# A GNN layer pair on one core: key and tail loads split over the queues, a later first scatter, one vector operand in PSUM, a norm by centring

## The chip, the cores and the metric

The kernel runs on one core of a Trainium2 chip. The metric is the time of one execution on the device in microseconds (us). The kernel before was timed three times.

## The reference, cut to what matters

There are 100,000 nodes with 64 features each, 25,000 edges sorted by destination, and everything is fp32.

```python
h = maximum(layernorm(x), 0)
# attention over edges (rows = src, cols = dst), 4 heads of 16
q, k, v = h[src] @ Wq, h[dst] @ Wk, h[dst] @ Wv
e = exp(clip(sum_head(q * k), -10, 10))
x = x + segment_sum(e * v, src) / (segment_sum(e, src) + 1e-8)
h = maximum(layernorm(x), 0)
# two sage layers; mean over the edges that arrive at a node
g = maximum(mean(h[src] by dst) @ W1l + b1 + h @ W1r, 0)
x = x + mean(g[src] by dst) @ W2l + b2 + g @ W2r      # g[src] is recomputed per edge
```

## The kernel before, in words

The edges lie as 128 partitions x 196 columns and are worked off in 49 rounds of four columns (512 edges). Nodes are worked off densely, 2048 a chunk (128 partitions x 16 rows) or 1024 a unit (128 x 8 rows); the last chunk is a tail of 106 partitions, and it is chunk 0 in the order of work. POOL (the GpSimd queue) does every access by index: an indirect DMA gathers 128 rows of a table, or adds 128 rows into one (line 452 gathers, line 463 adds, in helpers that all stages share). Its order is written out by hand. `scatter` waits for the sums of its round (`sums_ready`), for the landing of the scatter before it (`scattered`), and in the first two stages for the row numbers (`row_ready`).

1. **Start.** POOL fills constants and masks (lines 432 to 446). SP loads the source and destination keys (lines 305 to 310), each as one copy of 127 partitions and one of the last partition, then ten weights (317), then stores 49 pieces of zeros over the table `att_sums` (323). VectorE (DVE) waits for both keys and the masks and makes `x_rows`, the list by which POOL gathers (586).
2. **Attention, 49 rounds.** POOL gathers the rows of x of both ends of four edge columns (8 gathers a round), DVE takes statistics, ScalarE (ACT) norms, TensorE (PE) transposes and multiplies, DVE makes scores and weighted values. `compare(b)` (618 to 623) finds which edges of the round have the same key: four `scalar_tensor_tensor` over 128, 256, 384 and 512 columns with `key_row` and the mask `upto`, both in SBUF. PE multiplies values with this matrix (965), ACT copies the sums (839), POOL adds them into `att_sums` (four scatters a round).
3. **Sage, 49 rounds.** POOL gathers four times from `att_sums` (516), then adds the sums of three rounds earlier into `agg_sums` (`LEAD` is 3, line 518). A gather batch reuses the buffer of four rounds earlier and waits for `he_ready` of that round. DVE waits for the batch and for the chunk of x and of `att_sums` that SP has loaded, and does for the edges (256 elements) and the nodes (1024 elements) of the round: add 1e-8, reciprocal, multiply (752, 754), add x (756, 758), statistics, `compare`, then `shift_e` (766), and the row numbers. All operands of the multiplications and additions are in SBUF. ACT makes `h_e` and `cat_e` (907, 913) as Relu(scale * x + shift), so it waits for `shift_e`. SP stores the chunk of x1.
4. **Out.** POOL gathers 30 batches from `agg_sums` ahead, then for 49 rounds adds into `out` and gathers two columns, and at the end adds 74 units of 256 KB (550). PE, ACT and DVE run 98 node units through two layers beside it.

Of the kernel before, what the change touches and what calls it, by code (L numbers as in the profile page):

```python
# [5 lines left out]
N, E, D, HEADS, HID = 100000, 25000, 64, 4, 128  # L6
# [6 lines left out]
PAD_KEY = N + TILES * P  # L13
TABLE = -(-(PAD_KEY + 1) // (ROUNDS * P // 4)) * (ROUNDS * P // 4)
# [6 lines left out]
TAIL = (N - FULL * CHUNK) // ROWS  # L21
NB = 4
# [5 lines left out]
assert COLS == ROUNDS * TILES and FULL + 1 == ROUNDS and FULL * CHUNK + TAIL * ROWS == N  # L28
# [33 lines left out]
def gnn_kernel(nc, x, src, dst, Wq, Wk, Wv, W1l, b1, W1r, W2l, b2, W2r, out):  # L62
# [5 lines left out]
    with ctx:  # L68
        def sb(name, shape, dt=fp32):
            return ctx.enter_context(nc.sbuf_tensor(name, shape, dt))  # L70
# [15 lines left out]
        x1_dram = nc.dram_tensor("x1_dram", [N, D], fp32).ap()  # L86
# [6 lines left out]
        zeros = work[:, :]  # L93
        eps = sb("eps", [P, 1])
# [87 lines left out]
        shift_e = sb("shift_e", [P, 2, TILES])  # L182
# [10 lines left out]
        h_pair = gT[1][:].rearrange("p (j e d) -> p j e d", e=2, d=D)  # L193
# [7 lines left out]
        x1_e = [sb("x1_e", [P, TILES, D]), q_sb]  # L201
# [17 lines left out]
        CATT, G = bank[:, 0:2, :], [bank[:, 2, :], bank[:, 3, :]]  # L219
        MSG, LAST_SUMS, Y = bank[:, 4, :], bank[:, 5, :], [bank[:, 6, :], bank[:, 7, :]]  # L220
# [3 lines left out]
        s_plain = sem("masks_filled")  # L224
# [22 lines left out]
        shift_e_ready, he_ready = sem("shift_e_ready"), sem("h_edge_ready")  # L247
# [11 lines left out]
        def chunk_of(t):  # L259
            return t[0:FULL * CHUNK, :].rearrange("(c p r) w -> c p (r w)", p=P, r=ROWS), \  # L260
                t[FULL * CHUNK:N, :].rearrange("(p r) w -> p (r w)", r=ROWS)

# [40 lines left out]
        def _(sp):  # L303
            last = E - (P - 1) * COLS
            for key, given in ((src_key, src), (dst_key, dst)):
                flat = key[:].rearrange("p a b -> p (a b)")
                if key is src_key:
                    sp.wait_ge(s_fill, 2)
                sp.dma_start(flat[0:P - 1, :], given[0:(P - 1) * COLS].rearrange("(p c) -> p c", c=COLS)).then_inc(s_keys, 16)
                sp.dma_start(flat[P - 1:P, 0:last], given[(P - 1) * COLS:E].rearrange("(p c) -> p c", p=1)).then_inc(s_keys, 16)  # L310
# [42 lines left out]
            att_chunks, att_t = chunk_of(att_sums)  # L353
            x1_chunks, x1_t = chunk_of(x1_dram)

            def chunk_rows(tile, c):
                return tile[0:P if c else TAIL].rearrange("p r w -> p (r w)")

            def load_x(c):
                sp.dma_start(chunk_rows(xb[c % NB], c), x_chunks[c - 1] if c else x_t).then_inc(loaded[c % NB], 16)  # L360

            def load_sums(c):
                sp.dma_start(chunk_rows(tb[c % NB], c), att_chunks[c - 1] if c else att_t).then_inc(loaded[c % NB], 16)
# [7 lines left out]
            for c in range(ROUNDS):  # L371
                if c + NB - 1 < ROUNDS:
                    if c:
                        sp.wait_ge(stored[(c - 1) % NB], ((c - 1) // NB + 1) * 16)
                    load_x(c + NB - 1)
                    load_sums(c + NB - 1)
                sp.wait_ge(x1_ready, c + 1)
                sp.dma_start(x1_chunks[c - 1] if c else x1_t, chunk_rows(xb[c % NB], c)).then_inc(stored[c % NB], 16)
# [51 lines left out]
        def _(pool):  # L430
# [133 lines left out]
        def _(dve):  # L564
# [16 lines left out]
            dve.wait_ge(s_keys, 64)  # L581
# [7 lines left out]

            V.tensor_copy(cnt_inv[:], src_key[:])  # L590
# [23 lines left out]
            def compare(b):  # L614
                dve.wait_ge(key_row_in[b % 2], 16 * (b // 2 + 1))
                if b >= 2:
# [32 lines left out]
            def statistics(of, n, negative=False):  # L649
                deviations(of, n, negative)  # L650
                V.tensor_tensor(ssq[:, 0:n], ssq2[:, 0:n], diff[:, 0:n], ALU.add).then_inc(ssq_ready, 1)

# [85 lines left out]
            for i in range(ROUNDS):  # L738
                n, b = i % NB, SAGE + i
                sums_e, sums_n = att_got[n], tb[n]  # L740
                dve.wait_ge(got_att[n], (i // NB + 1) * 64)
                e_sum = mark(V.tensor_scalar(z_inv[:], sums_e[:, :, D:W], 1e-8, None, ALU.add))
                dve.wait_ge(loaded[n], (i // NB + 1) * 32)
# [5 lines left out]
                dve.wait_ge(v_step, e_inv)  # L749
                if i >= 2:  # L750
                    dve.wait_ge(kept_h, i - 1)
                e_mul = mark(V.tensor_tensor(by_head(x1_e[i % 2][:]), by_head(sums_e[:, :, 0:D]), bcast(z_inv[:], HD), ALU.mult))
                dve.wait_ge(v_step, n_inv)
                n_mul = mark(V.tensor_tensor(by_head(sums_n[:, :, 0:D]), by_head(sums_n[:, :, 0:D]), bcast(zn[:], HD), ALU.mult))
                dve.wait_ge(v_step, e_mul)
                e_add = mark(V.tensor_tensor(x1_e[i % 2][:], x1_e[i % 2][:], edge[:, i], ALU.add))
                dve.wait_ge(v_step, n_mul)
                V.tensor_tensor(xb[n], xb[n], sums_n[:, :, 0:D], ALU.add).then_inc(x1_ready, 1)
                dve.wait_ge(v_step, e_add)
                dve.wait_ge(rstd_ready, b)  # L760
                deviations(x1_e[i % 2][:], TILES, True)
                link(V.scalar_tensor_tensor(out=ssq[:, 0:TILES], in0=ssq2[:, 0:TILES], scalar=D * EPS, in1=diff[:, 0:TILES], op0=ALU.add, op1=ALU.add))
                V.tensor_tensor(ssq[:, TILES:2 * TILES], ssq[:, 0:TILES], cnt_sq[:, i, :], ALU.mult).then_inc(ssq_ready, 1)
                compare(b)
                dve.wait_ge(rstd_ready, b + 1)
                V.scalar_tensor_tensor(out=shift_e[:], in0=mean2[:, 0:TILES].unsqueeze(1).broadcast_to([P, 2, TILES]), scalar=0.5,
                                       in1=rstd[:, 0:2 * TILES].rearrange("p (a t) -> p a t", a=2),
                                       op0=ALU.mult, op1=ALU.mult).then_inc(shift_e_ready, 1)
                target(b)
# [49 lines left out]
        def _(act):  # L819
# [20 lines left out]

            A.preload_act_table_set("natural_log_exp_and_others")
# [58 lines left out]
            for i in range(ROUNDS):  # L900
                b = SAGE + i
                rsqrt(2 * TILES, b, 0.0)
                act.wait_ge(shift_e_ready, i + 1)
                if i >= 2:
                    act.wait_ge(sum_done, b - 1)
                for j in range(TILES):
                    ins = A.activation(h_e[i % 2][:, j, :], x1_e[i % 2][:, j, :], ACT.Relu, bias=shift_e[:, 1, j:j + 1],  # L907
                                       scale=rstd[:, TILES + j:TILES + j + 1])
                ins.then_inc(he_ready, 1)
                if i + 2 < ROUNDS:  # L910
                    load_key_row(b + 2)
                for j in range(TILES):
                    ins = A.activation(cat_e[:, i, j, 1, :], x1_e[i % 2][:, j, :], ACT.Relu, bias=shift_e[:, 0, j:j + 1], scale=rstd[:, j:j + 1])
                ins.then_inc(kept_h, 1)
                copy_sums(b, SUMS[b % 2], D)
# [224 lines left out]
```

## Time and profile before

| | us |
|---|---|
| three runs, median (lowest, highest) | 2374.13 (2372.23, 2375.22) |
| profiled execution | 2379.48 |
| its span | 2377.7 |
| busy in it: POOL / PE / DVE / ACT | 1853.1 / 1450.4 / 1166.5 / 1082.2 |
| mean granted clock of TensorE | 0.776 |

The profile is of one execution. The span is from its first instruction to its last event; 1.8 us of the execution lie outside it. POOL's busy time leaves out the issue of its DMAs, which the timeline shows as 0.30 us of idle time before each one. "Releaser" is the event for which an engine was waiting.

### The profile page before, as it was taken

How to read it: one execution, taken by the hardware profiler on the slowest of the kernel's cores; microseconds unless marked ns; L12 is line 12 of the kernel's file. 1: busy time of each engine (PE TensorE's matmuls, PEld its weight loads, DVE VectorE, ACT ScalarE, POOL GpSimd, SP SyncE). 2: the span in 40 equal slices, each digit the busy share in tenths (PEclk: the TensorE clock that was granted, in tenths of full speed). 3: DMA queues.
4: the chain of work that ended last, by engine and by line, in shares of the span. 5: the costliest groups of instructions: out<-in, count | busy, mean ns of one | idle time of the engine just before them, and what ended most of it. 6: DMA issues, size and time to landing. Idle time of an engine off the chain costs nothing. (4 is left out here: it accounts for less than half of the span.)

```text
span 2377.7 us, 29913 instructions
## 1 busy us (share of the span) xinstructions
PE 1450.4 (61%) x8164; PEld 1124.5 (47%) x8164; DVE 1166.5 (49%) x5383; ACT 1082.2 (46%) x2993; POOL 1853.1 (78%) x1462
## 2 busy tenths in 40 slices
PE   2466666666666653333333333349998899888884
PEld 1344454444444442332323233236787777776563
DVE  4365545565665645555554555524543433443441
ACT  3457552222222212222222222249976666666993
POOL 6778877777777776888888888867778878776787
PEclk9778777888898875555555555569999999999997
DMA  8944444444444446756656566456655555555799
GB/s 296 342 96 107 93 93 95 99 112 98 105 106 98 106 103 161 199 151 156 169 154 170 148 164 157 101 110 182 169 112 100 92 94 100 95 94 90 127 233 146
DMA packets 312686, 322.33 MB, mean 136 GB/s; under 512 B 210908, under 2 KB 215266, under 8 KB 312520
## 3 DMA queue, kind: packets, MB, share of 16 engines
q1 hardware_dynamic: 177560, 229.28, 29.4%
q0 software_dynamic: 120416, 65.25, 25.1%
q10 hardware_dynamic: 14544, 25.90, 3.5%
q8 instruction: 67, 1.10, 0.2%
q14 instruction: 99, 0.81, 0.1%
HBM read 175.46 MB, written 144.82 MB: 135 GB/s over the span
## 5 line engine op out<-in xcount | busy, mean ns | idle before, releaser
L965 PE MATMUL bank<-h_e,same 128*128 128x64 f32 x1960 | 345.7, 354 | 445.1 <-ACT h_e L907 443.4
L965 PEld LDWEIGHTS bank<-h_e,same 128*128 128x128 f32 x1960 | 332.3, 266 | 454.4 <-ACT h_e L907 452.6
L452 POOL DMA_INDIRECT got<-in_x,x_rows x352 | 341.3, 970 | 116.3 <-issue 100.6
L463 POOL DMA_INDIRECT agg_sums<-sums,dst_row x196 | 337.6, 1722 | 78.7 <-issue 59.2
L463 POOL DMA_INDIRECT out<-sums,dst_row x196 | 311.3, 1588 | 90.2 <-issue 89.6
L463 POOL DMA_INDIRECT att_sums<-sums,sum_row x196 | 313.9, 1601 | 68.7 <-issue 58.3
L1062 PE MATMUL bank<-catT,w 128*128 128x512 f32 x490 | 267.0, 628 | 55.4 <-ACT catT L927 53.1
L939 ACT ACTIVATE area<-area,shift,rstd 128x64 f32<-128x64 f32 x784 | 269.3, 429 | 0.5 <-DVE shift L776 0.5
L1075 PEld LDWEIGHTS bank<-w2r,gT 128*128 128x128 f32 x1568 | 209.6, 196 | 91.9 <-issue 69.5
L452 POOL DMA_INDIRECT got<-att_sums,src_key x196 | 201.5, 1028 | 62.1 <-issue 54.9
L839 ACT COPY sums<-bank 128x256 f32<-128x256 f32 (+1 forms) x147 | 55.4, 377 | 422.5 <-PE bank L965 320.3
L452 POOL DMA_INDIRECT big<-agg_sums,src_key x196 | 189.5, 967 | 63.8 <-issue 57.8
L1007 PE MATMUL bank<-big 128*128 128x391 bf16 x392 | 147.7, 377 | 130.3 <-DVE big L702 127.3
L776 DVE SCALAR_TENSOR_TENSOR shift<-mean,rstd 128x8 f32<-128x8 f32 x98 | 16.5, 169 | 405.0 <-ACT rstd L833 400.6
L1075 PE MATMUL bank<-w2r,gT 128*128 128x64 f32 x1568 | 203.7, 274 | 0.0
L620 DVE SCALAR_TENSOR_TENSOR same<-key_row,keys_f,upto 128x128 f32<-128x128 f32 (+3 forms) x392 | 193.2, 549 | 7.2 <-DMA key_row<-key_dram 7.2
L921 ACT ACTIVATE gT<-bank,b1c 128x512 f32<-128x512 f32 x245 | 168.9, 689 | 36.6 <-PE bank L1062 33.4
L965 PE MATMUL bank<-vals,same 128*128 128x68 f32 x980 | 141.6, 309 | 63.5 <-DVE vals L670 63.4
L636 DVE BATCH_NORM_STATS2 stats<-got 128x6 f32<-128x64 f32 x352 | 48.8, 210 | 253.2 <-DMA got<-in_x,x_rows 253.2
L993 PE MATMUL bank<-big 128*128 128x392 bf16 x392 | 104.6, 446 | 111.7 <-ACT big L870 80.3
L965 PEld LDWEIGHTS bank<-vals,same 128*128 128x128 f32 x980 | 134.6, 221 | 72.9 <-DVE vals L670 72.9
L927 ACT COPY catT<-bank 128x512 f32<-128x512 f32 x245 | 141.2, 576 | 56.8 <-PE bank L1044 56.4
(137 smaller groups left out, 2771.0 us busy)
## 6 DMA issues: line engine op xcount, KB each, us to landing
att_sums<-work SPq DMA_DIRECT2D x49, 552.5 KB
area<-att_sums SPq DMA_DIRECT2D x48, 544.0 KB, 5.3
agg_sums<-work SPq DMA_DIRECT2D x49, 520.0 KB, 2.9
key_row<-key_dram ACTq DMA_DIRECT2D x98, 256.0 KB, 4.8
area<-x_dram SPq DMA_DIRECT2D x97, 256.0 KB, 4.4
area<-agg_sums SPq DMA_DIRECT2D x97, 256.0 KB, 4.9
area<-in_x SPq DMA_DIRECT2D x48, 512.0 KB, 4.1
x_dram<-area SPq DMA_DIRECT2D x48, 512.0 KB, 2.8
```

Source lines behind the costliest of these rows:

```text
L452: pool.indirect_dma_start(out=to, out_offset=None, in_=table, in_offset=bass.IndirectOffsetOnAxis(ap=row, axis=0)).then_inc(s, 16)
L463: pool.indirect_dma_start(out=table, out_offset=bass.IndirectOffsetOnAxis(ap=row_of(j), axis=0), in_=values[:, j, :], in_offset=None, comp ...
L620: ins = V.scalar_tensor_tensor(out=same[b % 2][:, pieces(j):pieces(j + 1)], in0=key_row[b % 2][:, 0:w], scalar=keys_f[:, b, j:j + 1], in1= ...
L839: A.copy(sums[b % NB][:, 0:TILES * width], of[:, 0:TILES * width]).then_inc(sums_ready, 1)
L921: A.activation(gT[g % 2][:], G[g % 2], ACT.Relu, bias=b1c[:, 0:1]).then_inc(g_ready, 1)
L927: A.copy(catT[g % 2][:], CATT[:, g % 2, :]).then_inc(catT_copied, 1)
L939: ins = A.activation(cat[s % NB][:, r, 1, :], xa[s % NX][:, r, :], ACT.Relu, bias=shift[:, r:r + 1], scale=rstd[:, r:r + 1])
L965: ins = T.matmul(to[:, i * width:(i + 1) * width], same[b % 2][:, pieces(j) + i * P:pieces(j) + (i + 1) * P], values[:, j, :], start=(j == ...
L993: ins = T.matmul(HIST[:, h, 0:HI + 1], low[i % 2][:, t, h * P:(h + 1) * P], high[i % 2][:, t, :], start=(c == 0), stop=(c == COLS - 1))
L1007: T.matmul(HIST[:, c % 2, 0:HI], one, hist_hi[:, h, :], start=(h == 0), stop=False)
L1062: T.matmul(G[g % 2], w1[:], catT[g % 2][:], start=True, stop=True).then_inc(g_done, 1)
L1075: ins = T.matmul(to[:, o:o + D], gT[g % 2][:, t * P:(t + 1) * P], w2r[:], start=not direct, stop=not direct or (q == 1 and t == 3))
```

## The change

1. The keys are each loaded by three copies, of 112, 15 and 1 partitions, the source's by SP as before, the destination's by ACT's queue, ahead of its table load.
2. The tail chunk of x is loaded by copies of 96 and 10 partitions. The tail chunks of `att_sums` and `x1_dram` are loaded and stored as whole chunks of 128 partitions; `x1_dram` gets as many rows as the tables.
3. In sage POOL adds the sums of four rounds earlier (`NB` is 4) instead of three: five batches are gathered before the first scatter, and four scatters follow the last gather instead of three.
4. `upto` is copied into a PSUM bank once, and `compare` reads it there, in attention and in sage. In sage the products of lines 752 and 754 are written to PSUM, and the additions of 756 and 758 read them there.
5. In sage DVE subtracts the mean (`centre`, 256 elements, both inputs in SBUF) before `compare`, into a free buffer; `shift_e` and its wait for `rstd_ready` are gone, and ACT's Relu takes a scale alone. The wait for `kept_h` moves from before the multiplication to before `centre`.

```diff
+WHOLE = P - 16
+TAIL_WHOLE = TAIL // 16 * 16
...
-        x1_dram = nc.dram_tensor("x1_dram", [N, D], fp32).ap()
+        x1_dram = nc.dram_tensor("x1_dram", [TABLE, D], fp32).ap()
...
+        UPTO, N_ATT, E_ATT = bank[:, 0, :], bank[:, 2:4, :].rearrange("p a (r d) -> p (a r) d", d=D), bank[:, 6, 0:TILES * D].rearrange("p (t d) -> p t d", d=D)
...
+            flat = src_key[:].rearrange("p a b -> p (a b)")
+            sp.wait_ge(s_fill, 1)
+            for a, z in ((0, WHOLE), (WHOLE, P - 1)):
+                sp.dma_start(flat[a:z, :], src[a * COLS:z * COLS].rearrange("(p c) -> p c", c=COLS)).then_inc(s_keys, 16)
+            sp.dma_start(flat[P - 1:P, 0:last], src[(P - 1) * COLS:E].rearrange("(p c) -> p c", p=1)).then_inc(s_keys, 16)
...
+                if c == 0:
+                    for a, z in ((0, TAIL_WHOLE), (TAIL_WHOLE, TAIL)):
+                        sp.dma_start(flat(xb[0][a:z]), x_t[a:z, :]).then_inc(loaded[0], 16)
...
-                if i >= LEAD:
-                    scatter_agg(i - LEAD)
-            for i in range(ROUNDS - LEAD, ROUNDS):
+                if i >= NB:
+                    scatter_agg(i - NB)
+            for i in range(ROUNDS - NB, ROUNDS):
                 scatter_agg(i)
...
+            V.tensor_copy(UPTO, upto[:]).then_inc(s_upto, 1)
...
-                                                 scalar=keys_f[:, b, j:j + 1], in1=upto[:, (TILES - 1 - j) * P:],
+                                                 scalar=keys_f[:, b, j:j + 1], in1=UPTO[:, (TILES - 1 - j) * P:],
...
+            def centre(of, to, n):
+                return V.scalar_tensor_tensor(out=to, in0=bcast(mean2[:, 0:n], D), scalar=-0.5, in1=of, op0=ALU.mult, op1=ALU.add)
...
+                e_mul = mark(V.tensor_tensor(by_head(E_ATT), by_head(sums_e[:, :, 0:D]), bcast(z_inv[:], HD), ALU.mult))
+                dve.wait_ge(v_step, n_inv)
+                n_mul = mark(V.tensor_tensor(by_head(N_ATT), by_head(sums_n[:, :, 0:D]), bcast(zn[:], HD), ALU.mult))
+                dve.wait_ge(v_step, e_mul)
+                e_add = mark(V.tensor_tensor(x1_e[:], E_ATT, edge[:, i], ALU.add))
+                dve.wait_ge(v_step, n_mul)
+                V.tensor_tensor(xb[n], xb[n], N_ATT, ALU.add).then_inc(x1_ready, 1)
...
+                centre(x1_e[:], x_mid[i % 2], TILES).then_inc(xm_ready, 1)
                 compare(b)
-                dve.wait_ge(rstd_ready, b + 1)
-                V.scalar_tensor_tensor(out=shift_e[:], in0=mean2[:, 0:TILES].unsqueeze(1).broadcast_to([P, 2, TILES]), scalar=0.5,
...
+            act.wait_ge(s_fill, 2)
+            for a, z in ((0, WHOLE), (WHOLE, P - 1)):
+                A.dma_start(flat[a:z, :], dst[a * COLS:z * COLS].rearrange("(p c) -> p c", c=COLS)).then_inc(s_keys, 16)
+            A.dma_start(flat[P - 1:P, 0:last], dst[(P - 1) * COLS:E].rearrange("(p c) -> p c", p=1)).then_inc(s_keys, 16)
...
-                    ins = A.activation(h_e[i % 2][:, j, :], x1_e[i % 2][:, j, :], ACT.Relu, bias=shift_e[:, 1, j:j + 1],
-                                       scale=rstd[:, TILES + j:TILES + j + 1])
+                    ins = A.activation(h_e[i % 2][:, j, :], x_mid[i % 2][:, j, :], ACT.Relu, scale=rstd[:, TILES + j:TILES + j + 1])
```

## Rows read from the trace of the kernel before

**Rows 1.** Busy by stage: attention, sage, out; stretch, us, PE, PEld, DVE, ACT, POOL, PEclk, DMA, GB/s.

```profile
14.23:898.79 884.56, 536.59 (x2750) 374.30 (x2750) 480.83 (x2238) 310.19 (x934) 694.05 (x588) 0.83 0.52 131
898.79:1577.70 678.91, 221.90 (x980) 212.69 (x980) 367.20 (x1462) 179.93 (x559) 539.03 (x393) 0.50 0.60 155
1577.70:2233.08 655.38, 599.71 (x3899) 469.05 (x3900) 271.25 (x1427) 495.02 (x1251) 500.82 (x393) 0.97 0.56 113
```

**Rows 2.** Groups of POOL's instructions by line: busy us, mean ns, idle before.

```profile
L463 POOL DMA_INDIRECT agg_sums<-sums,dst_row x196 | 337.6, 1722 | 78.7 <-issue 59.2 <-DMA agg_sums<-sums,dst_row 10.5 <-ACT sums L839 8.9
L463 POOL DMA_INDIRECT att_sums<-sums,sum_row x196 | 313.9, 1601 | 68.7 <-issue 58.3 <-DMA att_sums<-sums,sum_row 8.5 <-DVE sum_row L632 2.0
L463 POOL DMA_INDIRECT out<-sums,dst_row x196 | 311.3, 1588 | 90.2 <-issue 89.6 <-DMA big<-agg_sums,src_key 0.3 <-DMA out<-sums,dst_row 0.3
L452 POOL DMA_INDIRECT got<-att_sums,src_key x196 | 201.5, 1028 | 62.1 <-issue 54.9 <-DVE dst_row L632 3.4 <-DMA att_sums<-sums,sum_row 2.6
L452 POOL DMA_INDIRECT big<-agg_sums,src_key x196 | 189.5, 967 | 63.8 <-issue 57.8 <-DMA big<-agg_sums,src_key 4.2 <-DMA agg_sums<-sums,dst_row 1.8
```

**Rows 3.** Timeline of sage, DVE's long products and additions and POOL's starts inside them.

```profile
914.37 1.21 DVE L754 TENSOR_TENSOR area<-area,zn 128x1024 f32<-128x1024 f32 x1
915.12 1.28 POOL L452 DMA_INDIRECT got<-att_sums,src_key  x1 [0.31 <-issue]
915.84 1.22 DVE L758 TENSOR_TENSOR area<-area 128x1024 f32<-128x1024 f32 x1
916.70 1.17 POOL L452 DMA_INDIRECT got<-att_sums,src_key  x1 [0.30 <-issue]
...
1497.88 2.27 POOL L463 DMA_INDIRECT agg_sums<-sums,dst_row  x1 [0.30 <-issue]
...
1525.69 2.29 POOL L463 DMA_INDIRECT agg_sums<-sums,dst_row  x1 [0.30 <-issue]
```

**Rows 4.** Timeline of sage, POOL's first and last start inside `compare`, with the last's instruction.

```profile
933.93 1.88 POOL L463 DMA_INDIRECT agg_sums<-sums,dst_row  x1 [0.30 <-issue]
...
1542.01 0.48 DVE L620 SCALAR_TENSOR_TENSOR same<-key_row,keys_f,upto 128x256 f32<-128x256 f32 x1
1542.17 1.75 POOL L463 DMA_INDIRECT agg_sums<-sums,dst_row  x1 [0.30 <-issue]
```

**Rows 5.** Timeline of attention, POOL's first and last start inside line 702, with the first's instruction.

```profile
384.16 0.62 DVE L702 SCALAR_TENSOR_TENSOR big<-big,hi_f,bank 128x391 f32<-128x391 f32 x1
384.54 1.57 POOL L463 DMA_INDIRECT att_sums<-sums,sum_row  x1 [0.30 <-issue]
...
863.78 1.56 POOL L463 DMA_INDIRECT att_sums<-sums,sum_row  x1 [0.30 <-issue]
```

**Rows 6.** DVE's groups of one form: 256 elements, without and with a PSUM operand.

```profile
L659 DVE TENSOR_TENSOR qk<-bank,q_sb 128x256 f32<-128x256 f32 x49 | 20.7, 422 | 51.5 <-ACT q_sb L860 51.5
L756 DVE TENSOR_TENSOR x_e<-x_e,big 128x256 f32<-128x256 f32 x25 | 10.5, 419 | 0.0
```

**Rows 7.** The start: packets from 3.2 to 9.2 us, then timeline rows.

```profile
DMA packets 176, 0.14 MB, mean 23 GB/s; under 512 B 3, under 2 KB 176, under 8 KB 176
...
4.40 0.53 POOL L445 TENSOR_SCALAR_AFFINE_SELECT upto<-upto 128x128 f32<-128x128 f32 x1
12.66 0.36 DVE L586 TENSOR_SCALAR x_rows<-src_key 128x196 int32<-128x196 int32 x1 [9.34 <-DMA dst_key<-in_dst]
14.23 1.27 POOL L452 DMA_INDIRECT got<-in_x,x_rows  x1 [9.30 <-DVE x_rows L586]
```

**Rows 8.** Timeline of sage's first round: DVE's wait for the tail chunk, POOL's for sums.

```profile
913.25 0.34 DVE L744 TENSOR_SCALAR zn<-area 128x64 f32<-128x64 f32 x1 [3.37 <-DMA area<-att_sums]
...
927.72 1.63 POOL L463 DMA_INDIRECT agg_sums<-sums,dst_row  x1 [8.60 <-ACT sums L839]
```

**Rows 9.** Timeline of sage's end: the last of POOL's rounds of scatters.

```profile
1568.74 1.56 POOL L463 DMA_INDIRECT agg_sums<-sums,dst_row  x1 [2.48 <-DMA agg_sums<-sums,dst_row]
```

**Rows 10.** Busy early in the out stage, columns as in rows 1.

```profile
1600.00:1700.00 100.00, 97.79 (x566) 65.27 (x564) 48.98 (x289) 98.71 (x268) 75.61 (x81) 1.00 0.67 180
```

More of the change, by code:

```diff
@@ L27 @@
 ZA = TABLE * D // (ROUNDS * P)
-assert COLS == ROUNDS * TILES and FULL + 1 == ROUNDS and FULL * CHUNK + TAIL * ROWS == N
+assert COLS == ROUNDS * TILES and FULL + 1 == ROUNDS and FULL * CHUNK + TAIL * ROWS == N and (FULL + 1) * CHUNK <= TABLE
 assert TABLE * W % (ROUNDS * P) == 0 == TABLE * D % (ROUNDS * P)
@@ L93, in gnn_kernel @@
         zeros = work[:, :]
+        mid = work[:, 0:R8 * D].rearrange("p (r d) -> p r d", d=D)
         eps = sb("eps", [P, 1])
@@ L192, in gnn_kernel @@
         gT = two(sb, "gT", [P, 4 * P])
-        h_pair = gT[1][:].rearrange("p (j e d) -> p j e d", e=2, d=D)
+        h_mid, h_pair = (t[:].rearrange("p (j e d) -> p j e d", e=2, d=D) for t in gT)
+        x_mid = [t[:, :, 0, :] for t in (h_mid, h_pair)]
         hT = catT[0]
@@ L352, in _, with flat @@
             x_chunks, x_t = chunk_of(x)
[L353 to L357, printed above, removed]
+            att_chunks, x1_chunks = all_chunks_of(att_sums), all_chunks_of(x1_dram)
+            def flat(tile):
+                return tile.rearrange("p r w -> p (r w)")
             def load_x(c):
-                sp.dma_start(chunk_rows(xb[c % NB], c), x_chunks[c - 1] if c else x_t).then_inc(loaded[c % NB], 16)
+                if c == 0:
+                    for a, z in ((0, TAIL_WHOLE), (TAIL_WHOLE, TAIL)):
+                        sp.dma_start(flat(xb[0][a:z]), x_t[a:z, :]).then_inc(loaded[0], 16)
+                else:
+                    sp.dma_start(flat(xb[c % NB]), x_chunks[c - 1]).then_inc(loaded[c % NB], 16)
             def load_sums(c):
-                sp.dma_start(chunk_rows(tb[c % NB], c), att_chunks[c - 1] if c else att_t).then_inc(loaded[c % NB], 16)
+                sp.dma_start(flat(tb[c % NB]), att_chunks[c - 1 if c else FULL]).then_inc(loaded[c % NB], 16)
             sp.wait_ge(s_ones, 4)
@@ L377, in _ @@
                 sp.wait_ge(x1_ready, c + 1)
-                sp.dma_start(x1_chunks[c - 1] if c else x1_t, chunk_rows(xb[c % NB], c)).then_inc(stored[c % NB], 16)
+                sp.dma_start(x1_chunks[c - 1 if c else FULL], flat(xb[c % NB])).then_inc(stored[c % NB], 16)
             for n in range(NB):
@@ L651, in statistics, with scaled @@
                 V.tensor_tensor(ssq[:, 0:n], ssq2[:, 0:n], diff[:, 0:n], ALU.add).then_inc(ssq_ready, 1)
+            def centre(of, to, n):
+                return V.scalar_tensor_tensor(out=to, in0=bcast(mean2[:, 0:n], D), scalar=-0.5, in1=of, op0=ALU.mult, op1=ALU.add)
+            def scaled(of, to, n):
+                return V.scalar_tensor_tensor(out=to, in0=of, scalar=0.0, in1=bcast(rstd[:, 0:n], D), op0=ALU.max, op1=ALU.mult)
             def by_head(t):
@@ L742, in _ @@
                 e_sum = mark(V.tensor_scalar(z_inv[:], sums_e[:, :, D:W], 1e-8, None, ALU.add))
-                dve.wait_ge(loaded[n], (i // NB + 1) * 32)
+                dve.wait_ge(loaded[n], (i // NB + 1) * 32 + (16 if n == 0 else 0))
                 n_sum = mark(V.tensor_scalar(zn[:], sums_n[:, :, D:W], 1e-8, None, ALU.add))
@@ L750, in _ @@
+                V.tensor_tensor(xb[n], xb[n], N_ATT, ALU.add).then_inc(x1_ready, 1)
+                dve.wait_ge(v_step, e_add)
+                dve.wait_ge(rstd_ready, b)
+                deviations(x1_e[:], TILES)
+                link(V.scalar_tensor_tensor(out=ssq[:, 0:TILES], in0=ssq2[:, 0:TILES], scalar=D * EPS, in1=diff[:, 0:TILES], op0=ALU.add, op1=ALU.add))
+                V.tensor_tensor(ssq[:, TILES:2 * TILES], ssq[:, 0:TILES], cnt_sq[:, i, :], ALU.mult).then_inc(ssq_ready, 1)
                 if i >= 2:
@@ L912, in _ @@
                 for j in range(TILES):
-                    ins = A.activation(cat_e[:, i, j, 1, :], x1_e[i % 2][:, j, :], ACT.Relu, bias=shift_e[:, 0, j:j + 1], scale=rstd[:, j:j + 1])
+                    ins = A.activation(cat_e[:, i, j, 1, :], x_mid[i % 2][:, j, :], ACT.Relu, scale=rstd[:, j:j + 1])
                 ins.then_inc(kept_h, 1)
```

37 lines of the change are left out of this document (11 added, 26 removed).

## The prediction

> **What bounds the kernel now.** I read the busy times by stage first. POOL is not the busiest engine on paper: in attention it is busy 694 of 885 us, in sage 539 of 679 [rows 1]. But each of its instructions is preceded by 0.30 us of issue that isn't counted. With it, 588 instructions in attention make 694 + 176 = 870 of 885 us, and 393 in sage 539 + 118 = 657 of 679. POOL hardly rests, and what it waits for outside issue is short [rows 2]. So two kinds of things are worth time in these stages: the length of a POOL instruction, and POOL's few real gaps. DVE, ACT and PE have room there, PE even at a granted clock of 0.50, the 1.2 GHz level, throughout sage [rows 1]. In the out stage POOL is busy 501 us in 393 instructions, 619 of 655 us with issue [rows 1], and nothing of its work changes, so I let it move up as a block.
>
> Then I compared POOL's instructions of one kind between stages. A scatter of 256 values a partition takes 1722 ns in sage and 1588 in out, a gather 1028 and 967 [rows 2]. Over 196 of each that is 26.3 + 12.0 = 38.3 us which sage's POOL loses inside its instructions. The timeline says where. A gather normally takes 0.94, a scatter 1.55 to 1.57. Those that start inside a long DVE instruction with both inputs in SBUF are longer by about what is left of it: the scatter at 1525.69 takes 2.29, and 25 starts lie in the additions (first at 916.70), longer by 0.72 on average, 18 us together. 17 lie in the products of line 754 (915.12 to 1497.88), longer by 0.41, 7 us [rows 3]. 43 are held by `compare`, from that at 933.93 to that at 1542.17, 13 us [rows 4]. The counter-example carries the forecast: line 702 is of the same operation as `compare` but reads one input from PSUM. 73 starts of POOL fall inside it, and they are longer by 0.02 on average: 1.57 in the first, 1.56 in the last [rows 5].
>
> **Sage's rounds.** The additions and `compare` lose their second SBUF input, so they should behave as line 702. By my count of starts that is 18 + 13 = 31 us of some 41 in all (additions, products, `compare`, and 3 in smaller ones), so of the 38.3 between the stages about three quarters, 29 us. Two things give some back. The products keep two SBUF inputs and only write to PSUM, and `centre` is a new instruction of 256 elements with two SBUF inputs, some 0.42 us long [rows 6], where POOL begins its first gather. A start every fourth round held by 0.2 is 3 us. I take **26 us**. The ends: 12, if the starts that the additions now catch move into the products, and 36, if hardly any start is held.
>
> The trace shows no instruction with two SBUF inputs and a PSUM output. The Trainium skill (SBUF — State Buffer, SBUF: two separate sides) says that an instruction of DVE with two SBUF inputs takes a read and write port pair that it shares with GpSimd for its whole length, against GpSimd work that reads SBUF. By that rule the products' output in PSUM frees nothing and 7 us stay; without it up to 7 more would go. The sum goes without them.
>
> Does a PSUM operand make DVE slower? 256 elements take 422 ns with one and 419 without [rows 6], so 0. The opposite would be covered: DVE is busy 367 of sage's 679 us [rows 1], 7.5 in a round of 13.5. `centre` replaces `shift_e`, about 0.25 us more a round, under the same cover.
>
> **Attention.** `compare` is the only changed instruction. POOL's scatters take 1601 ns against 1588 in out, 2.6 us over 196 [rows 2], and out has small losses of its own. I take **4 us**, between 0 (phases move and other DVE work catches the starts) and 7. The copy of `upto` to PSUM, one instruction, comes after POOL's list is made and while DVE has no batch yet; without that cover it would be 0.5 us.
>
> **The start.** Both key copies of 127 partitions drain one behind the other at 23 GB/s [rows 7]: 2 x 97 KB take 8.5 us. DVE waits for them 9.34 us until 12.66, POOL until 14.23; the masks are done at 4.93 [rows 7]. If the keys land by then, DVE starts 7.7 us earlier. A small DMA's landing takes about 2.5 us [rows 9], and the last copy should be issued near 2.5 us, so 5.0 to 5.6. **7 us**, between 0 (still one engine's rate) and 7.7. SP's ten weights and the zeros follow earlier, since two copies leave its queue; ACT's three issues stand in front of a table load that nobody waits for. POOL's first scatter waits for the zeros, but 80 gathers of 1.27 us, 102 us, lie before it, and the zeros move up too.
>
> The trace has no copy of 112 rows, so only the bounds are the trace's. The Trainium skill (DMA: Bandwidth & Descriptors, Why a DMA increments its semaphore by 16 and not by 1) says that a copy uses the largest number of engines up to 16 that divides its outermost dimension: 1 for 127, 16 for 112, 15 for 15. By that rule it is the full 7; by issue from two queues alone, with one engine's rate for each copy, some 4.
>
> **Sage's edges.** POOL has gathered four batches by 919.1 and then waits 8.60 us for the first sums [rows 8]. The fifth batch puts 4 x (0.967 + 0.30) = 5.1 us of work there. The sums come earlier too: DVE waited 3.37 us more for the tail chunk [rows 8], now loaded by 128 partitions, and `h_e` no longer waits for `compare`, about 1 us. 927.7 - 4.4 = 923.3 is before 924.2, when the fifth batch is done, so the wait should go: 8.3 (5.1 if only the batch fills it). At the end it costs: each round of scatters waits for the landing of the one before, 2.48 us where no gathers lie between [rows 9], and there is one more such round. 8.3 - 2.5 = **5.8 us**, between 2.6 and 8.3. What is late next in the steady state is nothing: the sums of a round are ready a round before POOL now asks for them, and `copy_sums`, which waits for the scatter of four rounds before, finds it landed.
>
> **The sum.** 26 + 4 + 7 + 5.8 = 42.8, about 43 us. The profiled execution took 2379.5 (span 2377.7, 1.8 around it), so 2336.5 by its own time. It lies 5.3 above the median of the runs, and 2374.1 - 43 = **2331 us** is my number.
>
> **Rivals.** *A: the holds move.* POOL's starts and DVE's chain are tied, because DVE starts when the last gather has landed. Without holds by additions, the third scatter of the round may fall into the products each time, and the first gather into `centre`. For it: the products already catch 17 starts. Against it: 49 rounds have many phases. Sage's rounds then give 9 instead of 26: 2348. (The rule of the Trainium skill, SBUF — State Buffer, that two SBUF inputs take the shared pair would leave both instructions able to hold POOL.)
>
> *B: part of it doesn't do what it says.* The keys still come at one engine's rate (-7) or the first scatter still waits some us (-3): 2335 to 2341, inside the range.
>
> *C: slower.* In the out stage's first 100 us PE is busy 97.8 us, at full clock [rows 10]; in sage the clock is 0.50 while PE is busy a third of the time [rows 1]. If the clock stays at its lower level well into out, PE's work there takes up to twice as long. POOL's 30 batches of gathers hide it for about 25 us of delay. At half speed for a time t PE falls back by t/2. It decides against the change when t/2 is over 43 + 25, that is, when the clock stays low for 136 us; at 200 us the time is 2374 - 43 + 75 = 2406. Against it: PE's work in sage hardly changes, and the clock was high soon after 1600 us.
>
> **How the numbers follow.** Forecast 0.68, A 0.17, B 0.10, C 0.05. All low ends together are 0 + 0 + 2.6 + 12 = 15 us, all high ends 36 + 7 + 7.7 + 8.3 = 59. They won't all meet; I take 2315 below and, to take in A with a little less from the other terms, 2354 above. About 0.2% (5 us) is what a measurement of this kernel can tell from no change. Faster by more: 0.92 (forecast, B, nearly all of A). Within: 0.03, the rest of A with everything else at its low end. Slower: 0.05 (C).
>
> **What would show it.** First gather at about 7.2 us instead of 14.23. In sage no POOL instruction of over 2.1 us that begins inside line 758's or `compare`'s successor, scatters near 1.62 and gathers near 0.98 on average. No wait for sums before the first sage scatter, and four rounds instead of three with landing waits behind the last gather. A sage stage of about 647 us instead of 679, an out stage of the same 655. The forecast is wrong if starts inside the additions or `compare` are still held, if the products hold a start in most rounds (A), or if a shorter sage reappears as POOL idle time in out.

## The result, and the profile after

| | before | after |
|---|---|---|
| median of the runs on one chip (lowest, highest) | 2374.68 (2372.23, 2385.98), 4 runs | 2332.09 (2327.18, 2334.85), 4 runs |
| ratio of the times | | 0.983 [0.9806, 0.9854] |
| profiled execution | 2379.48 | 2327.18 |
| its span | 2377.7 | 2325.5 |

The change takes 42.6 us off the median; 43 were forecast, and 2331 us. The two profiled executions lie further apart, 52.2 us of span, since that of before was 4.8 above its median and that of after 4.9 below. So the stages below add up to 52.2 and not to 42.6. What makes runs of one kernel differ by such amounts was not looked into.

The busy times of after by stage (attention, sage, out; columns as in rows 1):

```profile
6.62:886.28 879.66, 537.21 (x2750) 373.75 (x2750) 480.30 (x2239) 310.10 (x934) 690.03 (x589) 0.83 0.54 131
886.28:1523.08 636.80, 220.50 (x980) 212.71 (x980) 378.91 (x1462) 149.13 (x559) 506.89 (x392) 0.50 0.63 165
1523.08:2180.33 657.25, 599.40 (x3892) 468.22 (x3892) 270.15 (x1421) 494.02 (x1248) 501.66 (x392) 0.97 0.57 113
```

Against [rows 1], attention is 4.9 us shorter, sage 42.1 shorter, out 1.9 longer. The first gather comes 7.6 earlier, the 74 additions at the end take 0.5 longer: 7.6 + 4.9 + 42.1 - 1.9 - 0.5 = 52.2. Nearly all of it lies where the forecast put it, and PE's granted clock is what it was in every stage.

POOL's groups, line for line with [rows 2]:

```profile
L474 POOL DMA_INDIRECT agg_sums<-sums,dst_row x196 | 316.0, 1612 | 68.6 <-issue 58.6 <-DMA agg_sums<-sums,dst_row 7.6 <-DVE dst_row L645 2.5
L474 POOL DMA_INDIRECT att_sums<-sums,sum_row x196 | 309.9, 1581 | 67.9 <-issue 59.8 <-DMA att_sums<-sums,sum_row 8.0
L474 POOL DMA_INDIRECT out<-sums,dst_row x196 | 311.4, 1589 | 91.0 <-issue 89.5 <-DMA out<-sums,dst_row 0.9 <-ACT sums L855 0.3
L463 POOL DMA_INDIRECT got<-att_sums,src_key x196 | 190.9, 974 | 62.0 <-issue 55.5 <-DMA att_sums<-sums,sum_row 2.5 <-DMA agg_sums<-sums,dst_row 1.8
```

Sage's scatters went from 1722 to 1612 ns, its gathers from 1028 to 974: 196 x (0.110 + 0.054) = 32.2 us, of 38.3 that could go. Attention's scatters went from 1601 to 1581, 3.9 us. In sage, what POOL waits beyond its issue fell from 20.5 to 10.4 us. So 32 of sage's 42 us are the length of instructions, and 10 are waits.

The timeline of after in sage: two of DVE's additions (line 775, one input in PSUM) and one of its products (line 771, both inputs in SBUF, output in PSUM), each followed by the POOL instruction that starts inside it.

```profile
1045.59 1.21 DVE L775 TENSOR_TENSOR area<-area,bank 128x1024 f32<-128x1024 f32 x1
1045.93 1.55 POOL L474 DMA_INDIRECT agg_sums<-sums,dst_row  x1 [0.30 <-issue]
...
1058.33 1.21 DVE L775 TENSOR_TENSOR area<-area,bank 128x1024 f32<-128x1024 f32 x1
1058.68 1.57 POOL L474 DMA_INDIRECT agg_sums<-sums,dst_row  x1 [0.30 <-issue]
...
942.64 1.22 DVE L771 TENSOR_TENSOR bank<-area,zn 128x1024 f32<-128x1024 f32 x1
943.09 2.19 POOL L474 DMA_INDIRECT agg_sums<-sums,dst_row  x1 [0.30 <-issue]
```

From here on one rule counts the starts: those with more than 0.2 us of the DVE instruction still ahead, and held means more than 0.1 us longer than the normal 1.55 (scatter) or 0.94 (gather). By it before had 26 held by the additions (19.2 us), 43 by `compare` (13.3) and 14 by the products of line 754 (6.8); the prediction's counts are the same within one for the additions and `compare`, and 17 for the products. In after the additions hold nothing any more: 15 starts lie in them, 0.04 us longer on average, and 57 lie in sage's `compare`, 0.02 longer. The products still hold. The scatter of 943.09 starts 0.77 us before the product ends, and is 0.64 longer than its normal 1.55. 14 starts lie in line 771, all of them scatters, and all are held, 5.4 us together.

The start and the first and last rounds of sage, from the timeline:

```profile
4.41 0.54 POOL L456 TENSOR_SCALAR_AFFINE_SELECT upto<-upto 128x128 f32<-128x128 f32 x1
5.05 0.36 DVE L597 TENSOR_SCALAR x_rows<-src_key 128x196 int32<-128x196 int32 x1 [1.74 <-POOL upto L456]
6.62 1.27 POOL L463 DMA_INDIRECT got<-in_x,x_rows  x1 [1.68 <-DVE x_rows L597]
6.90 0.69 DVE L601 COPY bank<-upto 128x512 f32<-128x512 f32 x1
...
911.69 1.83 POOL L474 DMA_INDIRECT agg_sums<-sums,dst_row  x1 [0.31 <-issue]
...
1485.16 1.55 POOL L474 DMA_INDIRECT agg_sums<-sums,dst_row  x1 [2.48 <-DVE dst_row L645]
1494.85 1.55 POOL L474 DMA_INDIRECT agg_sums<-sums,dst_row  x1 [2.56 <-DMA agg_sums<-sums,dst_row]
```

DVE now waits for the masks and no more for the keys. The first scatter of sage follows the gathers with issue time alone, where it waited 8.60 us [rows 8]. At the end there are four rounds of scatters with a landing wait, of 2.48 to 2.56.

### The profile page after: what moved, and what is told of

It is laid out like the page before. It is cut to its first block and busy times, and to the rows that moved or that the text cites. A ratio compares the mean times of both kernels' runs of the same rounds, so it can differ in the third digit from the quotient of the medians.

```text
span 2325.5 us, 29874 instructions
## 1 busy us (share of the span) xinstructions
PE 1446.4 (62%) x8164; PEld 1121.4 (48%) x8164; DVE 1177.1 (51%) x5384; ACT 1050.7 (45%) x2993; POOL 1818.4 (78%) x1462
## 5 line engine op out<-in xcount | busy, mean ns | idle before, releaser
L474 POOL DMA_INDIRECT agg_sums<-sums,dst_row x196 | 316.0, 1612 | 68.6 <-issue 58.6
L474 POOL DMA_INDIRECT att_sums<-sums,sum_row x196 | 309.9, 1581 | 67.9 <-issue 59.8
L463 POOL DMA_INDIRECT got<-att_sums,src_key x196 | 190.9, 974 | 62.0 <-issue 55.5
L633 DVE SCALAR_TENSOR_TENSOR same<-key_row,keys_f,bank 128x128 f32<-128x128 f32 (+3 forms) x392 | 190.9, 542 | 14.8 <-DMA key_row<-key_dram 14.6
## 6 DMA issues: line engine op xcount, KB each, us to landing
att_sums<-work SPq DMA_DIRECT2D x49, 552.5 KB, 20.5
```

The source lines that it names most:

```text
L463: pool.indirect_dma_start(out=to, out_offset=None, in_=table, in_offset=bass.IndirectOffsetOnAxis(ap=row, axis=0)).then_inc(s, 16)
L474: pool.indirect_dma_start(out=table, out_offset=bass.IndirectOffsetOnAxis(ap=row_of(j), axis=0), in_=values[:, j, :], in_offset=None, comp ...
```

## The experiments

The theory: a POOL instruction that starts inside a DVE instruction with two inputs in SBUF waits for its end, and with one input in PSUM it doesn't. The first rival: what one instruction no longer holds, the next holds, or the phase between POOL and DVE does the work by chance. The second: most of the gain is in the start and the edges of sage. Times are medians with the ratio to the kernel before on the same chip (its median there: 2369.4 for the first four experiments, 2373.1 for the next four, 2369.3 for the last three).

**1. Before, with only the PSUM operands** of `compare` and of the products and additions.

```diff
-                                                 scalar=keys_f[:, b, j:j + 1], in1=upto[:, (TILES - 1 - j) * P:],
+                                                 scalar=keys_f[:, b, j:j + 1], in1=UPTO[:, (TILES - 1 - j) * P:],
...
-                n_mul = mark(V.tensor_tensor(by_head(sums_n[:, :, 0:D]), by_head(sums_n[:, :, 0:D]), bcast(zn[:], HD), ALU.mult))
+                n_mul = mark(V.tensor_tensor(by_head(N_ATT), by_head(sums_n[:, :, 0:D]), bcast(zn[:], HD), ALU.mult))
...
-                V.tensor_tensor(xb[n], xb[n], sums_n[:, :, 0:D], ALU.add).then_inc(x1_ready, 1)
+                V.tensor_tensor(xb[n], xb[n], N_ATT, ALU.add).then_inc(x1_ready, 1)
```

> The kernel before with the PSUM operands of compare and of the additions alone. Theory (a start of POOL is held while VectorE runs an instruction with two SBUF inputs): sage's scatters fall from 1722 to about 1610 ns and its gathers from 1028 to about 975, POOL's instructions there lose 30 us, attention 4 us; the first gather stays at 14.2 and the wait of 8.6 us before the first sage scatter stays; total about 2340 us. Rival (the holds went because the fifth batch shifts the phase between POOL and VectorE): scatters and gathers of sage stay near 1722 and 1028 ns, total about 2372 us.

2344.1, ratio 0.9894 [0.9871, 0.9916], 25 us, with 20 to 31 inside the interval. In its profile sage is 31 us shorter than in [rows 1] and attention 3.5; the profiled execution of before was itself 4.8 us above its median. Its POOL groups:

```profile
L464 POOL DMA_INDIRECT agg_sums<-sums,dst_row x196 | 318.2, 1623 | 77.5 <-issue 58.2 <-DMA agg_sums<-sums,dst_row 10.4 <-ACT sums L842 8.8
L453 POOL DMA_INDIRECT got<-att_sums,src_key x196 | 190.6, 973 | 61.9 <-issue 55.5 <-DMA agg_sums<-sums,dst_row 4.0 <-DMA att_sums<-sums,sum_row 2.5
```

The lengths fall nearly as far as in the full change (1612, 974), while the wait of 8.8 us for the first sums stands as before. This part alone carries the larger half of the gain.

**2. Before, with only the fifth batch**: `LEAD` in the loop replaced by `NB`.

> The kernel before with the fifth batch gathered ahead in sage alone. Theory: sage's scatters and gathers stay near 1722 and 1028 ns; the wait before the first sage scatter falls from 8.6 us to 0 to 3.5, and one more landing wait of 2.5 us stands at the end; total 2366 to 2371 us. Rival (phase): scatters near 1610 ns, gathers near 975, sage 32 us shorter or more, total about 2336 us.

2368.0, ratio 0.9985 [0.9962, 1.0008]: no change that can be measured. Its POOL groups and the wait that took the old one's place:

```profile
L463 POOL DMA_INDIRECT agg_sums<-sums,dst_row x196 | 327.2, 1669 | 72.8 <-issue 57.3 <-DMA agg_sums<-sums,dst_row 13.0 <-ACT sums L839 2.1
L452 POOL DMA_INDIRECT got<-att_sums,src_key x196 | 202.2, 1032 | 65.2 <-issue 53.3 <-DMA agg_sums<-sums,dst_row 4.3 <-ACT h_e L907 3.5
...
924.42 1.05 POOL L452 DMA_INDIRECT got<-att_sums,src_key  x1 [3.49 <-ACT h_e L907]
```

The fifth batch needs the buffer of the first, and `h_e` isn't ready at that time. And in this profile the scatters are 53 ns shorter, 10 us over 196, with every operand where it was: fewer starts are held by DVE's long instructions (19 by the additions instead of 26, 32 by `compare` instead of 43). So the rival about the phase may be partly true, for as long as there is something that holds. The times don't show it: they allow a gain of 9 us at most. It rests on one profile of each kernel, and before's was one of its longer executions.

**3. After, with the operands of `compare` and the additions back in SBUF** (the products' output too).

```diff
-                n_mul = mark(V.tensor_tensor(by_head(N_ATT), by_head(sums_n[:, :, 0:D]), bcast(zn[:], HD), ALU.mult))
+                n_mul = mark(V.tensor_tensor(by_head(sums_n[:, :, 0:D]), by_head(sums_n[:, :, 0:D]), bcast(zn[:], HD), ALU.mult))
...
-                V.tensor_tensor(xb[n], xb[n], N_ATT, ALU.add).then_inc(x1_ready, 1)
+                V.tensor_tensor(xb[n], xb[n], sums_n[:, :, 0:D], ALU.add).then_inc(x1_ready, 1)
...
-                                                 scalar=keys_f[:, b, j:j + 1], in1=UPTO[:, (TILES - 1 - j) * P:],
+                                                 scalar=keys_f[:, b, j:j + 1], in1=upto[:, (TILES - 1 - j) * P:],
```

> The kernel after with the operands of compare and of the additions back in SBUF, all else as changed. Theory: the holds return, sage's scatters near 1700 ns and gathers near 1025, total 2332 + 35 = about 2367 us. Rival (phase): scatters stay near 1612, gathers near 974, total within 4 us of 2332.

2356.1, ratio 0.9943 [0.9921, 0.9965]. Against 0.983 that is 27 us of 2370. POOL's groups, and one start inside an addition, from its timeline:

```profile
L474 POOL DMA_INDIRECT agg_sums<-sums,dst_row x196 | 323.2, 1649 | 69.5 <-issue 58.5 <-DMA agg_sums<-sums,dst_row 10.9
L463 POOL DMA_INDIRECT got<-att_sums,src_key x196 | 204.4, 1043 | 61.9 <-issue 51.2 <-DMA agg_sums<-sums,dst_row 7.3 <-DMA att_sums<-sums,sum_row 2.5
...
1030.34 1.21 DVE L775 TENSOR_TENSOR area<-area 128x1024 f32<-128x1024 f32 x1
1030.37 2.62 POOL L474 DMA_INDIRECT agg_sums<-sums,dst_row  x1 [0.30 <-issue]
```

This scatter starts 0.03 us into the addition and takes 2.62; those of after that start 0.34 into theirs take 1.55 and 1.57. The holds are back: 9.7 us by `compare`, 8.6 by the additions of 1024 elements and 2.5 by those of 256, 7.9 by the 1024-element products. It is less than before had (1649 against 1722 ns), since the additions hold 12 starts here and held 26 there, so the full price of 35 that I expected didn't come. That a shifted phase is the reason is not shown.

**4. After, with the products freed too**: the reciprocals are written to PSUM and the products read them there.

```diff
-                n_inv = mark(V.reciprocal(zn[:], zn[:]))
+                n_inv = mark(V.reciprocal(Z_N, zn[:]))
...
-                n_mul = mark(V.tensor_tensor(by_head(N_ATT), by_head(sums_n[:, :, 0:D]), bcast(zn[:], HD), ALU.mult))
+                n_mul = mark(V.tensor_tensor(by_head(N_ATT), by_head(sums_n[:, :, 0:D]), bcast(Z_N, HD), ALU.mult))
```

> The kernel after with the reciprocals written to PSUM too, so that the products of sage read one input from there; their outputs stay in PSUM. If the inputs alone decide whether a start is held: the 14 scatters held inside the 1024-element product (5.4 us) go, scatters fall from 1612 to about 1585 ns, total about 2327 us. If something else of that instruction holds them (its length or its output in PSUM): 1612 ns and about 2332 us stay. If a PSUM input makes the products slower, they take over 1.22 us, which nobody waits for.

2318.9, ratio 0.9799 [0.9776, 0.9822]. Against after's 0.983 that is 7 us, which the two intervals together leave uncertain by 8. But sage is 630.1 in its profile against 636.8, and experiment 9, which has the same change, lies 11 us below after on one chip (2318.2 against 2329.4, with no overlap of their runs). Its scatters, its products, and a start in one of them:

```profile
L477 POOL DMA_INDIRECT agg_sums<-sums,dst_row x196 | 309.5, 1579 | 68.4 <-issue 58.5 <-DMA agg_sums<-sums,dst_row 7.4 <-DVE dst_row L648 2.5
...
L774 DVE TENSOR_TENSOR bank<-area,bank 128x1024 f32<-128x1024 f32 x49 | 59.6, 1216 | 0.0
...
1029.89 1.22 DVE L774 TENSOR_TENSOR bank<-area,bank 128x1024 f32<-128x1024 f32 x1
1030.37 1.56 POOL L477 DMA_INDIRECT agg_sums<-sums,dst_row  x1 [0.30 <-issue]
```

Now no product holds a start (26 lie in them, 0.01 us longer on average), and scatters stand a little below out's length (1588). Since the output was in PSUM in both kernels and only an input moved, it is the inputs of this instruction that decide. By this the trace agrees with the rule of the Trainium skill (SBUF — State Buffer, SBUF: two separate sides) that I had set against the change: it names two SBUF inputs and no output, and in after the products with their output in PSUM held all 14 starts.

**5. After, with the keys unsplit**: 127 partitions and 1, each key still on its own queue (the same edit for the source's in SP).

```diff
-for a, z in ((0, WHOLE), (WHOLE, P - 1)):
-    A.dma_start(flat[a:z, :], dst[a * COLS:z * COLS].rearrange("(p c) -> p c", c=COLS)).then_inc(s_keys, 16)
+A.dma_start(flat[0:P - 1, :], dst[0:(P - 1) * COLS].rearrange("(p c) -> p c", c=COLS)).then_inc(s_keys, 16)
```

> The kernel after with each key again one copy of 127 partitions and one of the last, but still the source's from SP and the destination's from ACT's queue. If the split over engines is what counts, and an unsplit copy runs on one engine and the same one for both queues, the bytes still leave at 23 GB/s: first gather near 13 us instead of 6.6. Rival (two queues are what counts): each key drains at its own 23 GB/s, first gather near 9.5 us. If neither counts: 6.6.

One execution, 2338.0. Its timeline at the start:

```profile
1.31 0.52 ACTq L859 DMA_DIRECT2D dst_key<-in_dst  x1
...
12.74 0.36 DVE L596 TENSOR_SCALAR x_rows<-src_key 128x196 int32<-128x196 int32 x1 [9.43 <-DMA dst_key<-in_dst]
...
14.31 1.26 POOL L462 DMA_INDIRECT got<-in_x,x_rows  x1 [9.38 <-DVE x_rows L596]
```

The first gather comes at 14.31, as before (14.23 in [rows 7]). The second queue gives nothing by itself: although issued 0.2 us after the source's, at 1.31, the destination's copy lands as late as behind it in one queue. All 7.7 us come from the split (6.61 to 6.62 with it, in every such kernel). No trace shows on which engine a copy runs, but it fits the rule of the Trainium skill (DMA: Bandwidth & Descriptors, Why a DMA increments its semaphore by 16 and not by 1) by which both copies of 127 rows would sit on one engine.

**6. After, with `LEAD` of 3 in sage.**

> The kernel after with three rounds of lead in sage instead of four. If the fifth batch's worth is the wait that it fills: four batches are gathered at about +20 us of the stage, the sums are there at about +21.5 (907.9 - 886.3), so a wait of 1 to 2 us returns at the start, one landing wait of 2.5 us goes at the end, and the total is within 3 us of 2332. Rival (the lead shifts the phase and so the holds, as the kernel before with the fifth batch alone showed with 10 us): scatters lengthen from 1612 to 1650 ns and the total is 8 to 12 us longer.

2326.4, ratio 0.980 [0.9763, 0.9837], not slower than after. The first scatter:

```profile
909.27 1.63 POOL L474 DMA_INDIRECT agg_sums<-sums,dst_row  x1 [2.35 <-ACT sums L855]
```

It waits 2.35 us, and there is one landing wait of 2.5 fewer at the end. Sage is 637.2 against 636.8. In the changed kernel the fifth batch is worth nothing that a run shows, and the scatters stay at 1619 ns against 1612, not the 1650 of the rival.

**7. After, with the tail of 106 partitions and `shift_e`** instead of whole tail chunks of `att_sums` and x1, and instead of `centre`.

> The kernel after with the tail chunk of the sums loaded and that of x1 stored by 106 partitions, and with shift_e in place of centring (ACT waits for it behind compare). Theory: they only let the first sums come earlier; the first sage scatter finds a wait of 3 to 4 us instead of none, as the kernel before with the fifth batch alone showed (3.5), and the rest of sage is as before within 2 us: total 2332 to 2338 us. Rival (centring's own instruction holds POOL): without it the gathers of sage shorten below 974 ns and the total is under 2330 us.

2333.0, ratio 0.9823 [0.9789, 0.9856]. The median shows nothing; the profile shows sage at 642.8, 6 us more, and a wait that after doesn't have:

```profile
910.98 1.02 POOL L464 DMA_INDIRECT got<-att_sums,src_key  x1 [3.86 <-ACT h_e L934]
```

It is the wait of experiment 2. So these two parts together make room for the fifth batch, about 4 us by this row; which of the two does it was not separated. The other 2 us lie in the products, which hold 15 starts and 7.1 us instead of 14 and 5.4.

**8. Experiment 4 with 27 batches gathered ahead in out instead of 30**, so that some scatters no longer wait for a landing with no gather between.

> The kernel after with the products' reciprocals in PSUM and 27 instead of 30 batches gathered ahead in the out stage, so that gathers lie between the rounds of scatters for 44 rounds instead of 38. Theory (POOL is the bound to the end, and its waits of 2.4 us for a landing are real time): five or six waits of 2.1 us beyond issue go, total about 2307 us against 2319 with the reciprocals alone. Rival (a late batch holds PE's edge groups, or PE, ACT and DVE bound the end): the waits come back elsewhere, total 2316 us or more.

2321.2 where 2307 was expected, ratio 0.9768 [0.9734, 0.9803], which can't be told from experiment 4's 0.9799, run on another chip. Out is 655.3 against 653.2 in experiment 4, so its profile shows no gain. The timeline says why:

```profile
1648.04 0.37 ACT L858 COPY sums<-bank 128x256 f32<-128x256 f32 x1
...
1658.85 0.34 SPq L418 DMA_DIRECT2D out<-area  x1
...
1662.18 1.63 POOL L477 DMA_INDIRECT out<-sums,dst_row  x1 [9.52 <-issue]
```

At the end of out 5 landing waits of 2.3 us and more are left of 11, but POOL waits 9.5 us before its first scatter of out. It isn't the sums that it lacks, as I took it for when I wrote the expectation of experiment 9: the first were copied at 1648.04, 14 us earlier. Before this scatter POOL also waits for the 24 stores that SP makes directly to `out` (`direct_out` in the kernel). The last of them is issued at 1658.85, and POOL goes on 3.3 us later. So by the timeline this store bounds the start, and no smaller `AHEAD` helps as long as it comes then; no run tried it.

**9. Experiment 4, with the mean in PSUM for `centre` and 29 batches ahead.**

> The kernel after with the reciprocals and the mean of sage in PSUM, so that no long VectorE instruction of sage has two SBUF inputs, and 29 batches gathered ahead in out. Theory: sage's scatters near 1575 ns and gathers near 970; with 29 batches POOL comes to the first scatter of out about 143 us into the stage, where the sums are just there (with 27 it waited 9.5 us from 133 to 142), and two waits of 2.1 us go. Total 2319 - 1 - 4 = about 2314 us. Rival (AHEAD gives nothing at any value, since PE, ACT and DVE bound the stage too): 2318 us.

2318.2, ratio 0.9777 [0.9752, 0.9802]: the same as experiment 4 (2318.9) within what can be told, not the 2314 expected. Sage is 629.4 against 630.1, out 656.0 against 653.2. `centre` held 8 starts in experiment 4, 1.4 us together, too few to matter, and holds none here. With it gone, not one of sage's 392 gathers and scatters is held.

**10. After, unchanged, once more.**

> The kernel after itself, unchanged, beside the others on the same chip. About 0.983 of the kernel before; its sage stage within 3 us of 637, its out stage within 3 us of 657. If sage differs by more, the phase between POOL and VectorE is not settled by the program and single profiles say less than taken here.

2329.4, ratio 0.983 [0.9801, 0.9859]; sage 636.3, out 657.3, attention 880.1. The stages of this kernel's two profiles agree within 0.5 us. Over all profiles the spread is wider: out, which changes only in experiments 8 and 9, lies between 653.2 and 660.0, and attention with `compare`'s mask in PSUM between 878.6 and 883.1. So differences of 5 us in sage can be read, and those of 2 or 3 in the other stages can't.

**11. After, with `compare`'s mask alone in SBUF.**

> The kernel after with compare alone reading its mask from SBUF again; the additions keep their PSUM operand. Theory: compare's holds return alone, about 10 to 13 us in sage (gathers from 974 to about 1035 ns, scatters near 1612) and 4 us in attention: total 2345 to 2350 us. Rival (the additions were all of it): within 3 us of the kernel after.

2338.1, ratio 0.9865 [0.9837, 0.9894], 8.6 us above experiment 10 on the same chip; 16 to 21 were expected. Attention is 4.7 longer, sage 6.9. Its POOL groups:

```profile
L463 POOL DMA_INDIRECT got<-att_sums,src_key x196 | 197.5, 1008 | 62.1 <-issue 53.0 <-DMA agg_sums<-sums,dst_row 4.0 <-DMA att_sums<-sums,sum_row 2.6
L474 POOL DMA_INDIRECT att_sums<-sums,sum_row x196 | 313.5, 1600 | 68.6 <-issue 59.0 <-DMA att_sums<-sums,sum_row 7.7 <-DVE sum_row L645 1.9
```

`compare` falls on gathers in sage and on scatters in attention, and those are what it lengthens. But only 25 starts are held in sage, 6.9 us, where before had 43: here it meets fewer of them. A count of holds in one kernel is a price for that kernel alone.

## Why the prediction was right, point by point

**The theory** stands by four runs: adding the operands alone (experiment 1), taking them away (3, 11), and moving an input where the output had been in PSUM all along (4). The counter-example of line 702 [rows 5] was the right row to build on. The second of the two rivals, that most of the gain is in the start and the edges, falls with experiment 1: 25 of 42.6 us come without either.

**Sage's rounds, 26 us.** It was 32 in the profile, inside the range of 12 to 36. The 31 us of the additions and `compare` came almost to the letter: their starts were 19.2 + 13.4 us longer in before and are 0.6 + 1.1 in after. What was too large is what the forecast took off them. It scaled 31 to 29 by the difference between the stages, and it gave back 3 for `centre`, of whose starts one is held, by 0.2 us. The 7 left in the products came as told, with 5.4 (14 starts before, 14 after). Rival A, that the holds move into products and `centre`, is refuted by the same rows: 5.4 + 0.9 us in the products of 1024 and 256 elements and 0.2 in `centre`, not 24. The 32 are from one profile of each kernel; by medians experiment 1 gives 25 us for sage's rounds and attention together.

**Attention, 4 us.** It was 4.9 in the profile. Experiment 11 gives 4.7 for `compare` alone, and over all profiles attention takes 883.9 to 886.7 with the mask in SBUF (four kernels) and 878.6 to 881.1 with it in PSUM (eight, and 883.1 in experiment 5), and the copy of `upto` lies under POOL's first gathers (6.90, behind 6.62).

**The start, 7 us.** It was 7.6, nearly the 7.7 of the upper end: the keys had landed before the masks were done at 4.95, so the estimate of 5.0 to 5.6 for their landing was too late. The split does it, not the queues (experiment 5).

**Sage's edges, 5.8 us.** Of its two terms one came as forecast: the wait of 8.60 went. The other, 2.5 us for one more round of landing waits, didn't show. The first landing wait behind the last gathers was not an ordinary one in before:

```profile
1543.09 4.79 SPq L390 DMA_DIRECT2D area<-x_dram  x8
...
1549.48 1.56 POOL L463 DMA_INDIRECT agg_sums<-sums,dst_row  x1 [5.56 <-DMA agg_sums<-sums,dst_row]
```

SP began to issue eight loads for out, 2 MB, while the scatter of 1542.17 was still running (until 1543.92), and its landing took 3.1 us longer than the 2.48 of [rows 9]. In after the loads go out 1.2 us behind the scatter's end, at 1483.83, and the wait is 2.48:

```profile
1483.83 3.82 SPq L401 DMA_DIRECT2D area<-x_dram  x8
```

3.1 less by this collision and 2.5 more by the round about cancel. That the loads lengthen the landing was not tried by a run of its own, but the other traces agree: in experiments 2 and 3 the first load also goes out 0.8 and 0.7 us before the scatter's end, and the wait is 3.83 and 3.67; in the ten others it goes out 0.1 to 1.2 us behind the end, and the wait is 2.37 to 2.56. So the term of 5.8 was too small by about 4 us: POOL's waits in sage fell by 10. And the fifth batch isn't what the forecast took it for: once the first sums come earlier, a lead of three does as well (experiment 6). Alone it isn't measurable either (experiment 2).

**Rival C**, a clock that stays low into out, fell: 0.50 in sage and 0.97 in out, as before. Out grew by 1.9 us, where 0 was forecast, less than out's spread between profiles. The prediction gave this rival too much cover, 25 us: in before POOL's first scatter of out comes 153 us into the stage, and the last direct store, which it waits for too, is issued 142 us in and needs 3.3 more by experiment 8, so some 8 us are free. **Rival B** fell with the first gather at 6.62 and no wait at the first scatter.

**The sum.** By the medians 42.6, forecast 43; by the profiles 52.2. The terms mis-sized downwards (sage's rounds by 6, the edges by 4, start and attention by 1.5) lie together against the out stage and the additions at the end, 2.4. The remaining 9.6 between medians and profiles are the two profiled runs' own places among their kernels' runs. That the total was met within 0.4 us is therefore partly luck: by the profiles, in whose terms the sum was made, the change is worth 9 us more than forecast.

## What to carry to other kernels

Compare the mean length of the same instruction between stages: a difference of 0.1 us over some 200 instructions is 20 us that no list of waits shows, and the timeline tells which neighbour holds the starts. If one DVE instruction with an input in PSUM is seen to hold nothing, put one input of the long ones with two there, a small broadcast one if there is one; moving the output alone did nothing here. Moving an instruction's input is a remedy for that instruction, and an instruction with a single input may hold too, as the next section shows. A wait that is filled with more work ahead should be looked at again after its cause has been made earlier: either can be enough.

## What the runs showed of the hardware that was not expected

An operand in PSUM costs DVE nothing where it is an input (the addition 1209 ns against 1218, `compare`'s 256 columns 475 against 482), but something where it is the output of the short product: 256 elements went from 361 to 406 ns, while the product of 1024 elements stayed (1220 against 1216 ns). In experiment 4, with an input of the short product in PSUM as well, it took 370 ns.

```profile
L769 DVE TENSOR_TENSOR bank<-got,z_inv 128x256 f32<-128x256 f32 x49 | 19.9, 406 | 0.0
L771 DVE TENSOR_TENSOR bank<-area,zn 128x1024 f32<-128x1024 f32 x49 | 59.8, 1220 | 0.0
L775 DVE TENSOR_TENSOR area<-area,bank 128x1024 f32<-128x1024 f32 x49 | 59.2, 1209 | 0.0
L633 DVE SCALAR_TENSOR_TENSOR same<-key_row,keys_f,bank 128x256 f32<-128x256 f32 x98 | 46.6, 475 | 0.0
```

Two inputs in SBUF aren't the only thing that holds POOL. Line 692 of before, in attention, has one tensor as its input, in SBUF, and no PSUM operand. 23 gathers start in it: the 8 with 0.27 or 0.35 us of it left are 0.14 to 0.23 longer than 0.94, and the 15 that start in its first 0.09 us are not. In after (line 711) 13 of 21 are held, 1.9 us together. This is read from the starts; no run changed the instruction.

```profile
445.30 0.81 DVE L692 TENSOR_SCALAR big<-big,lane 128x896 bf16<-128x896 bf16 x2
445.40 1.17 POOL L452 DMA_INDIRECT got<-in_x,x_rows  x1 [0.30 <-DVE sum_row L632]
```

DVE isn't held in its turn: of the 49 additions of 1024 elements in before, 47 begin while a gather or scatter of POOL runs, and take 1.22 us like the other two.

And two copies from two queues, neither split over the partitions, are no faster than two in one queue (experiment 5).
